# VectorE's key sum placed ahead of the first norm's four normalisations in an 8-block linear-attention stage

### Which function is being tuned?

```python
q = x @ Wq + bq;  k = x @ Wk + bk;  v = x @ Wv + bv
Q = elu(q) + 1.0
K = elu(k) + 1.0
KV = einsum('nsh,nsh->nh', K, v)
Ksum = sum(K, axis=1)
Z = 1.0 / (Q * Ksum + EPS_Z)
V = Q * KV * Z
attn = gelu(V @ Wo + bo)
x = layernorm(attn + x, ln1_s, ln1_b)          # the first norm
h = gelu(x @ Wf1 + bf1)
ff = gelu(h @ Wf2 + bf2)
x = layernorm(ff + x, ln2_s, ln2_b)            # the second norm
```

### What was edited?

The operation that sums the keys, with its two waits, moves on VectorE's list from behind the first norm's normalisations (`norm(T1, xn1, ...)`) to ahead of them. Nothing else changes.

```diff
                 dve.tensor_scalar(qv[:, seq(n, 3), :], zz[:, :], nva[:, old], va[:, old], ALU.mult, ALU.add).then_inc(v_done, 1)
-            if there[4]:
-                dve.wait_ge(rs1_done, done(at - 4))
-                dve.wait_ge(u1_mm, done(at - 5))
-                norm(T1, xn1, 0, xn1_done)
             if there[1]:
                 one = bass.ds(seq(n, 1), 1)
                 dve.wait_ge(ek_done, done(at - 1))
                 dve.wait_ge(kv_done, done(at - 2))
                 dve.scalar_tensor_tensor(out=kk[:, :], in0=ex[:, 1, :], scalar=1.0, in1=re[:, 1, :],
                                          op0=ALU.min, op1=ALU.add, accum_out=ksum[:, one]).then_inc(k_done, 1)
+            if there[4]:
+                dve.wait_ge(rs1_done, done(at - 4))
+                dve.wait_ge(u1_mm, done(at - 5))
+                norm(T1, xn1, 0, xn1_done)
             if there[2]:
```

### What does the profiler show before the change?

One profiled execution on the slowest core, in us unless ns is written; L12 is line 12 of the kernel. 1 busy time (PEld: TensorE's weight loads), 2 busy tenths in 40 slices (PEclk: granted clock), 3 DMA queues, 4 the chain that ended last, 5 costly groups with the idle time before them and its releaser, 6 DMA issues. The chain is left out here.

```text
span 3813.5 us, 94289 instructions
## 1 busy us (share of the span) xinstructions
PE 3521.6 (92%) x25840; PEld 2441.2 (64%) x25841; DVE 3201.1 (84%) x10926; ACT 2885.7 (76%) x6075; POOL 2017.1 (53%) x2310
## 2 busy tenths in 40 slices
PE   7999859679999999999999995999999989999997
PEld 5777648535555555555555663777777567777755
DVE  6888656559998989898989994999998889999976
ACT  2333435489999999999999994899997479999944
POOL 1322337645555555555455554777775267777712
PEclk9999979889999999999999997999999999999998
DMA  1000121200000000000000000000000000000001
GB/s 33 10 11 10 41 70 51 74 20 2 8 2 7 2 7 2 7 2 7 2 7 2 4 1 34 1 0 0 0 0 7 0 3 0 0 0 0 0 0 45
DMA packets 58047, 45.11 MB, mean 12 GB/s; under 512 B 7389, under 2 KB 51490, under 8 KB 57762
## 3 DMA queue, kind: packets, MB, share of 16 engines
q1 hardware_dynamic: 53282, 34.06, 3.0%
q0 software_dynamic: 4608, 9.45, 0.9%
HBM read 30.38 MB, written 13.11 MB: 11 GB/s over the span
## 5 line engine op out<-in xcount | busy, mean ns | idle before, releaser
L270 PE MATMUL bank<-a_hid,a_w_f 128*128 128x512 f32 x1024 | 525.4, 596 | 0.0
L965 ACT ACTIVATE l_pb<-l_sm,l_nmx,l_rs 128x128 f32<-128x128 f32 x1024 | 494.4, 493 | 0.1
L380 ACT ACTIVATE a_hid<-bank,a_cols 128x512 f32<-128x512 f32 x512 | 347.4, 687 | 73.4 <-PE bank L46 71.9
L416 DVE TENSOR_SCALAR a_xn<-bank,a_mv,a_rstd 128x128 f32<-128x128 f32 x1024 | 347.6, 401 | 16.0 <-POOL a_rstd L494 5.9
L44 PE MATMUL bank<-a_x_lo,a_w_f_hi 128*128 128x512 f32 x512 | 345.3, 674 | 15.2 <-DVE a_x_lo L424 13.9
L494 POOL TENSOR_TENSOR a_rstd<-a_ve,a_mhalf 128x4 f32<-128x4 f32 x256 | 319.6, 1248 | 21.3
L492 POOL TENSOR_SCALAR a_ve<-a_mv 128x4 f32<-128x4 f32 x256 | 71.8, 281 | 417.0 <-DVE a_mv L75 417.0
L505 POOL TENSOR_TENSOR a_y<-a_ffo,xw_all 128x512 f32<-128x512 f32 x128 | 195.8, 1530 | 143.8 <-ACT a_ffo L386 143.5
L1058 DVE CUSTOM_DVE_ANT_0 l_sm<-bank,l_band 128x128 f32<-128x128 f32 x1024 | 233.4, 283 | 35.6 <-PE bank L819 33.2
L509 POOL TENSOR_TENSOR a_y<-a_att,xw_all 128x512 f32<-128x512 f32 x128 | 165.0, 1289 | 169.1 <-ACT a_att L398 169.1
L70 DVE BATCH_NORM_STATS2 a_st<-bank 128x6 f32<-128x128 f32 x1024 | 226.4, 281 | 22.2 <-PE bank L255 17.7
(11 more groups left out here) (309 smaller groups left out, 11289.8 us busy)
## 6 DMA issues: line engine op xcount, KB each, us to landing
l_xt<-in_L_attn_hidden_states SPq DMA_DIRECT2D x64, 64.0 KB, 1.7
x_tok<-xw_all SPq DMA_DIRECT2D x16, 256.0 KB, 2.3
gn_y<-y_tok SPq DMA_DIRECT2D x16, 256.0 KB, 2.8
a_w_f<-in_L_attn_Wf SPq DMA_DIRECT2D x16, 256.0 KB, 2.8
out_x<-n_xn SPq DMA_DIRECT2D x16, 256.0 KB, 2.3
ex_w<-in_L_ffn_W SPq DMA_DIRECT2D x8, 256.0 KB, 4.7
l_w_qkv<-in_L_ffn_wqkv SPq DMA_DIRECT2D x2, 768.0 KB, 4.4
ex_xin<-x_tok,src_all POOLq DMA_INDIRECT x72, 2.6
```

The costliest lines, as they stand in the source:

```text
L270: return pe.matmul(bank[:, F, :], w_f2[:, f, :], hid[:, f, :], start=(f == 0), stop=(f == FT - 1))
L380: act.activation(hid[:, f, :], bank[:, H + f % 2, :], ACT.Gelu_apprx_tanh, bias=col_f1(b, f)).then_inc(h_done, 1)
L416: last = dve.tensor_scalar(dst[:, c, :], tiles(src)[:, c, :], mv[:, i, c, 0:1], rstd[:, i, c:c + 1], ALU.subtract, ALU.mult)
L965: a = act.activation(pb[:, c % 2, h, :], sm[:, h, :], ACT.Exp, bias=nmx[:, h:h + 1], scale=rs[:, cc, h:h + 1], accum_out=psum[:, c % 2, h: ...
```

### How long did it take before?

| | |
|---|---|
| median of 3 runs | 3813.66 us (3813.44 to 3815.4) |
| profiled execution, its own time | 3815.31 us |
| its span | 3813.5 us |
| TensorE (PE) busy | 3521.6 us, 92% |
| VectorE (DVE) busy | 3201.1 us, 84% |
| ScalarE (ACT) busy | 2885.7 us, 76% |
| GpSimd (POOL) busy | 2017.1 us, 53% |
| linear-attention stage, 796 to 2308 us of the span | PE 1481.96, DVE 1363.45, ACT 1395.35, POOL 769.75 us busy in 1512 |

### Did it help?

About level: a run takes 0.25% less time than it did.

The kernel takes 3805.34 us (median of 14 runs, 3801.52 to 3809.56), against 3815.44 us for the kernel before beside it (14 runs, 3813.44 to 3819.29). The ratio is 0.9975 with a 95% interval from 0.9967 to 0.9983: faster by about 10 us.

The account below looks back on a forecast made before the run. TensorE bounds most of the stage, VectorE the hardware loop. 92.50 less eight times 11.40 is 1.30 us a block, over seven blocks 9.1 us: from 3813.7 to about 3804.6, taken as 3805; the slower way gives 3852 us.

Parts of the forecast that it names:

- The gain of VectorE: Hardware loop: key sum ahead of the normalisations avoids the residual sum; up to 0.86 us a step, loop falls to 11.40.
- The give-back: Small coefficients behind the normalisations may now wait for GpSimd's residual sum, keeping part of the 9.1 us; 3805 us taken.
- The cost: Normalised tile, taken by TensorE: ready about 0.76 us later, hidden by about 1.8 us spare.
- The way to a slower time: Key sum stretched by GpSimd's deviation operation to 2.1 us; normalised tile 0.3 us late in 128 steps, 3852 us.

### Why was the prediction right?

- **The cause.** The move is faster because VectorE's key sum and GpSimd's residual sum `y2` no longer run into each other in the steps of the hardware loop. Before, a key sum that began there while the residual sum ran took 1.54 us instead of 0.68. After, all 128 key sums take 679 to 694 ns. With the old order and the residual sum cut to 64 of 512 tokens, the kernel took 3806.72 us, against 3815 before and 3805.34 with the move; with the new order and the same cut, 3804.58 us. The 95% intervals of the three ratios to the kernel before overlap (0.9969 to 0.9987, 0.9967 to 0.9983, 0.9958 to 0.9982). In the traced runs the steps of the stage, without the turns from one block to the next, took 8.20 us less with the old order and the short sum, 8.65 us less with the move and 8.72 us less with both. So the collision accounts for nearly all that the steps gained, and no gain of the order as such could be told.
- **How two engines hold each other up.** The traces show both ways. In the loop before, the key sum that began 0.3 us behind the residual sum ended 0.56 us after it. In written-out steps before, where the two mostly began within 0.1 us of each other, the residual sum was the late one (1.83 us instead of 1.28), and a 128x1 coefficient operation of VectorE took 1.03 us until it was over. The normalisations, which read PSUM, take 1.37 us in their new place beside the residual sum and took 1.36 us in the old one, mostly ahead of it. These are rows of the kernel before, the normalisations of a loop step and then a written-out step:

```profile
1044.82 1.36 DVE L416 TENSOR_SCALAR a_xn<-bank,a_mv,a_rstd 128x128 f32<-128x128 f32 x4
...
1347.10 1.83 POOL L505 TENSOR_TENSOR a_y<-a_ffo,xw_all 128x512 f32<-128x512 f32 x1 [1.31 <-ACT a_ffo L386]
1347.12 0.68 DVE L445 SCALAR_TENSOR_TENSOR a_kk<-a_ex,a_re 128x512 f32<-128x512 f32 x1
...
1347.91 1.03 DVE L453 TENSOR_TENSOR a_va<-a_kvsum,a_rks 128x1 f32<-128x1 f32 x1
```

The Trainium skill, "SBUF — State Buffer", section "Who interferes with whom", states that a VectorE instruction with two SBUF inputs contends with a GpSimd instruction that reads SBUF, and that one with at most one SBUF input, outside the 2-port perf modes, doesn't. By that rule the key sum (two inputs in SBUF) collides and the normalisations (input in PSUM) don't; this case's traces agree, with 1.54 against 0.68 us and 1.37 against 1.36 us. Which of the two is late the starts in the trace don't settle when they lie close together: a key sum 0.14 us behind the residual sum took 1.69 us in a loop step before, and one 0.15 us behind it at a turn of the kernel after took 0.68, while that residual sum took 1.95.
- **Where it counts: only in the hardware loop.** The prediction had TensorE set the pace in written-out steps and VectorE in the loop. In the eight loop steps before, VectorE waited for no other engine, only 3.3 us for issue and 0.6 us between two of its own operations. After, eight loop steps take 91.25 us (before 92.50), and a written-out step 11.40 us as before. In seven blocks that is 8.75 us, where 9.1 was forecast; the forecast took 11.40 for the pace, and it is 11.406. The two profiled runs differ by 1.5 us more in their six turns between blocks, which vary between two lengths in either kernel. That the time came out within 0.4 us of the 3805 us forecast is in part luck: over 14 runs the kernel before took 3815.44 us and not the 3813.66 of the three runs the forecast started from, and the fall was 10.1 us and not 8.7.
- **The gain of VectorE is larger than that of the kernel.** Up to 0.86 us a step was forecast for VectorE. It divides into 0.15 us of a shorter step, 0.44 us in which VectorE now waits for TensorE's transposes at `xw` (the scale and shift of the first norm), and 0.24 us that the first coefficient operation gives back, since it now ends only with the residual sum (0.40 us, alone 0.16): 0.83 us together. This is no full balance: in the steps shown, VectorE's second `qv` operation, for instance, now takes 0.76 us instead of 0.69. The give-back was named as a risk that would keep part of the gain. It costs nothing, because it falls ahead of the 0.44 us wait.
- **The cost is hidden.** The normalised tile was forecast 0.76 us later, with 1.8 us spare. Counted from the start of the step's low part (the first operation on VectorE's list) it is ready 0.47 us later, 5.65 us instead of 5.18, and 1.28 us before TensorE takes it. So the delay was sized too large, on the safe side.
- **The way to a slower time did not come.** It had the key sum stretched to 2.1 us by GpSimd's deviation operation. In the loop step after, that operation runs from 1052.23 to 1053.49 us and the key sum begins 0.12 us before its end, at 1053.37; no key sum took more than 0.694 us.

With one more VectorE operation in each step (0.73 us from start to start) the kernel took 3841.79 us and the loop step went to 11.52 us, so VectorE's length does hold the loop. Its 36 us over the move are mostly not the loop's: 21 us came from the six turns between blocks and 6 us from one written-out step in each of six blocks. That run was expected at 3821 us.

### What carries over to other kernels?

Where an operation takes far longer in some steps than its median, look for the operation of another engine that ran beside it and ended when it did; here a swap in the order put operations that read PSUM beside GpSimd's sum, and the stretch was gone without any work removed. Such a stretch is worth only what the engine that sets the pace had been waiting: 0.15 us of VectorE's 0.83 us a step, in 56 of 128 steps. The start-to-start distance of one matmul of each step, in the loop (11.56 us) and out of it (11.40), gave that number ahead, where TensorE's busy time showed no idle at all (92.50 us busy in the 92.50 us of eight loop steps).

### What did the runs show of the hardware beyond that?

The turn from a block's written-out steps into the next block's loop has two lengths, in the kernels before and after and in both with the short residual sum: 13.8 to 14.1 us or 15.5 to 15.9 us from one output product to the next. In the kernel after it is three times the one and three times the other. Two turns of the kernel after, in the view of busy time by stretch: from and to, length, busy us of PE, PEld, DVE, ACT and POOL with the number of instructions, then the granted clock, DMA share and GB/s:

```profile
1018.00:1032.00 14.00, 11.64 (x39) 6.38 (x38) 9.30 (x36) 9.47 (x13) 5.29 (x6) 0.88 0.01 4
1390.00:1404.00 14.00, 11.62 (x46) 6.73 (x45) 9.31 (x36) 10.93 (x16) 5.39 (x7) 1.00 0.01 4
```

In both TensorE had stood still for about 2.4 us, since VectorE issues its low part 3.1 to 3.3 us late there. In the long turn the granted clock then falls: it is 0.61 and 0.54 from 1026 to 1030 us, which is mostly the lower of its two levels (1.2 of 2.4 GHz), 0.88 over the 14 us, and a pair of products takes 1.91 us instead of 1.02. In the short one it stays at 1.00. A long turn costs some 1.6 us more than a short one, so six of them make 10 us, as much as the change brings. That may be what makes the runs of one kernel differ by up to 8 us; each kernel has one profile, so it is not shown.

One more VectorE instruction a step made that late issue 5.1 to 5.5 us and the turns 17.8 to 18.9 us, which no theory here had in it.
